# Fourth head's scores of one group per attention turn written to the bank of queries and output tiles in place of the fourth score bank

### Which function is being tuned?

```python
q = _split_heads(Q @ W_q.T); k = _split_heads(K @ W_k.T); v = _split_heads(V @ W_v.T)
scores = jnp.einsum('bhqd,bhkd->bhqk', q, k) / jnp.sqrt(jnp.float32(D_K))
probs = jax.nn.softmax(scores, axis=-1)
out = jnp.einsum('bhqk,bhkd->bhqd', probs, v)
...
x = x + jnp.tanh(g_xattn[0]) * _L0_xattn_ref(_layernorm(x), ctx_1024, ctx_1024, ...)
x = x + jnp.tanh(g_ffn[0]) * _L0_ffn_ref(_layernorm(x), ...)
x = x + jnp.tanh(g_xattn[1]) * _L1_xattn_ref(_layernorm(x), ctx_1024, ctx_1024, mask, ...)
x = x + jnp.tanh(g_ffn[1]) * _L1_ffn_ref(_layernorm(x), ...)
```

### What does the change do?

In one group of each turn, the scores of the fourth head (head 3 of the four) are written to bank w and not to bank s3: in group 2 in all turns of layer 0, and in group 3 in the turns of layer 1 except the last. The function `score_bank` gives each score tile's bank and how often that bank has been used. In layer 0, the scores in w stand ahead of the first of the two `second_norm` transposes into w; in layer 1 they stand behind both merge tiles. The lists of uses of s3 and w follow. A wait of TensorE for the last low part of the keys (`banks_read(pe, 0)`) in turn 0 of layer 0 moves from ahead of the next turn's queries to ahead of scores 2. The number and the sizes of matmuls and exponentials stay as they are.

```diff
@@ -561,19 +561,25 @@
 
     route, merge = lay == 0, lay == 1
     if route:
+        FIFTH = 2
         S = Uses(["score"], ["score"] * 3 + ["bc"] + ["max"] * C + ["score"], ["score"] * 3 + ["bc"])
+        S3 = Uses(["score"], ["score"] * 2 + ["bc"] + ["max"] * C + ["score"], ["score"] * 2 + ["bc"])
         V = Uses(["q"] * 2, ["pv"] * C + ["q"] * 2 + ["o"] * 2, ["pv"] * C + ["o"] * 2)
-        W = Uses(["q"] * 2, ["ln2"] * 2 + ["q"] * 2 + ["o"] * 2, ["ln2"] * 2 + ["o"] * 2, ["ln2"] * 2,
-                 ["q"] * 2 + ["o"] * 2)
+        W = Uses(["q"] * 2, ["score"] + ["ln2"] * 2 + ["q"] * 2 + ["o"] * 2, ["score"] + ["ln2"] * 2 + ["o"] * 2, ["ln2"] * 2,
+                 ["score"] + ["q"] * 2 + ["o"] * 2)
         TB = Uses(["max"] * 8 + ["mt"], ["ln2"] * 2 + ["logits", "chosen", "mt"], ["ln2"] * 2 + ["logits", "chosen"],
                   ["ln2"] * 2 + ["logits", "chosen"], ["mt"])
     else:
+        FIFTH = 3
         S = Uses(["score"], ["score"] * 3 + ["ln1", "bc"] + ["max"] * C + ["score"],
                  ["score"] * 3 + ["bc"])
+        S3 = Uses(["score"], ["score"] * 2 + ["ln1", "bc"] + ["max"] * C + ["score"],
+                  ["score"] * 3 + ["bc"])
         V = Uses(["ln1"] + ["q"] * 2, ["pv"] * C + ["q"] * 2 + ["o"] * 2, ["pv"] * C + ["o"] * 2)
-        W = Uses(["merge"] * 2 + ["ln1"] + ["q"] * 2, ["merge"] * 2 + ["q"] * 2 + ["o"] * 2, ["o"] * 2)
+        W = Uses(["merge"] * 2 + ["ln1"] + ["q"] * 2, ["merge"] * 2 + ["score"] + ["q"] * 2 + ["o"] * 2, ["o"] * 2)
         TB = Uses(["merge"] * 2 + ["ln1"] + ["max"] * 8 + ["mt"], ["merge"] * 2 + ["mt"], [])
     M = Uses(([] if route else ["ln1"]) + ["max"] * 8, ["sum"], ["sum"])
+    SB = (S, S, S, S3)
     XS = 3 if merge else 5
     TQ = T // 4
 
@@ -846,17 +852,26 @@
             dve.wait_ge(xt_hi, C * j + c + 1)
             dve.tensor_tensor(xtl[:, c], xr[:, c], f(xth[:, c]), ALU.subtract).then_inc(xt_lo, 1)
 
+    def score_bank(i, g, b):
+
+        fifth = not (merge and last_turn(i))
+        if g == FIFTH and b == HJ - 1 and fifth:
+            return "w", W.n(i, "score", 0)
+        if g == 0:
+            return f"s{b}", SB[b].n(i, "score", -1)
+        return f"s{b}", SB[b].n(i, "score", g - 1 - (b == HJ - 1 and g > FIFTH and fifth))
+
     def max_bank(i, r, t):
 
         if i is None:
...
@@ -1143,8 +1161,9 @@
             last, tail = last_turn(i), route and not first_turn(i)
 
             def exp(h):
-                g, k = h // HJ, f"s{h % HJ}"
-                act.wait_ge(full[k], (S.n(i, "score", g - 1) if g else S.n(prior(i), "score", -1)) + 1)
+                g = h // HJ
+                k, use = score_bank(i if g else prior(i), g, h % HJ)
+                act.wait_ge(full[k], use + 1)
                 if g >= 2:
                     act.wait_ge(full["v"], V.n(i, "pv", g - 2) + 1)
                 act.activation(pr[:, h % RING, :], bank[k][0:S2, :], ACT.Exp, scale=SCALE)\
@@ -1570,22 +1589,23 @@
 
         def scores(i, j, g):
 
-            use = S.n(i, "score", g - 1)
             if g == 0:
                 pe.wait_ge(k_in, 16 * (j + 1))
                 for k, uses in WV:
                     pe.wait_ge(free[k], uses.n(i, "q", 1) + 1)
             for b in range(HJ):
-                pe.wait_ge(free[f"s{b}"], use)
+                k, use = score_bank(i, g, b)
+                pe.wait_ge(free[k], use)
             for n, rhs in enumerate((qh[:, g], ql[:, g], qh[:, g], mt[:, :])):
                 if g == 0 and n == 3:
                     pe.wait_ge(free["t"], TB.n(i, "mt", 0) + 1)
                 for b in range(HJ):
                     at = slice(b * DK, (b + 1) * DK)
                     lhs = kbd[at, g, b * S2:(b + 1) * S2] if n < 2 else (kl if n == 2 else mpick)[at, g, :]
-                    ins = pe.matmul(bank[f"s{b}"][0:S2, :], lhs, rhs[at], start=(n == 0), stop=(n == 3))
+                    k, _ = score_bank(i, g, b)
+                    ins = pe.matmul(bank[k][0:S2, :], lhs, rhs[at], start=(n == 0), stop=(n == 3))
                     if n == 3:
-                        ins.then_inc(full[f"s{b}"], 1)
+                        ins.then_inc(full[k], 1)
 
         def merge_tile(i, j, t):
 
@@ -1680,7 +1700,8 @@
             def values(g):
 
                 for b in range(HJ):
-                    pe.wait_ge(free[f"s{b}"], (S.n(i, "score", g - 1) if g else S.n(prior(i), "score", -1)) + 1)
+                    k, use = score_bank(i if g else prior(i), g, b)
+                    pe.wait_ge(free[k], use + 1)
                 if g == 0:
                     pe.wait_ge(free["m"], M.n(i, "sum", 0))
                     pe.wait_ge(v_in, 16 * (i + 1))
@@ -1726,6 +1747,8 @@
                 pe.wait_ge(free["t"], TB.n(B - 2, "mt", 0) + 1)
                 pe.wait_ge(free["w"], W.n(B - 2, "o", 1) + 1)
                 after[0].transposes(pe, None, (0, 1))
+            if route and first_turn(i):
+                banks_read(pe, 0)
             scores(i, i, 2)
             values(1)
             if merge and last_:
@@ -1744,8 +1767,6 @@
             if tail:
                 pe.wait_ge(e_lo, 1)
                 logits(i)
-            if route and first_turn(i):
-                banks_read(pe, 0)
             if not last_:
                 queries(i, 0)
             if route and last_:
...
```

More of the change, by code:

```diff
@@ L853, in max_bank @@
             return k, uses.n(None, "max", 2 * r + t // 2)
-        return f"s{t}", S.n(i, "max", r)
+        return f"s{t}", SB[t].n(i, "max", r)
     def turned(i, c):
         if i is not None:
-            return f"s{c}", S.n(i, "ln1", 0)
+            return f"s{c}", SB[c].n(i, "ln1", 0)
         return FOUR[c][0], FOUR[c][1].n(None, "ln1", 0)
@@ L934, in turn @@
                 after[0].load_x(sp, 1)
-                sp.wait_ge(full["s3"], S.n(i, "bc", 0) + 1)
+                sp.wait_ge(full["s3"], S3.n(i, "bc", 0) + 1)
                 after[0].load_weight(sp, 2)
@@ L954, in turn @@
                 for b in range(HJ):
-                    sp.wait_ge(full[f"s{b}"], S.n(i, "score", 2) + 1)
+                    k, use = score_bank(i, C - 1, b)
+                    sp.wait_ge(full[k], use + 1)
+                    if b == HJ - 2:
+                        sp.sem_inc(step, 1)
                 load_keys(sp, i + 1)
@@ L1000, in sync @@
             sp.wait_ge(xn_st, 16 * B)
-            sp.wait_ge(full["s3"], S.n(B - 1, "bc", 0) + 1)
+            sp.wait_ge(full["s3"], S3.n(B - 1, "bc", 0) + 1)
             after[0].load_ahead(sp, 2)
@@ L1192, in turn @@
             for q in range(C):
-                act.wait_ge(free[f"s{q}"], S.n(i, "bc", 0) + 1)
+                act.wait_ge(free[f"s{q}"], SB[q].n(i, "bc", 0) + 1)
                 act.activation(quarter(ath, q), quarter(pvs, q), ACT.Copy).then_inc(a_hi, 1)
@@ L1457, in turn @@
                 k, part_of = f"s{q}", quarter(pvs, q)
-                dve.wait_ge(full[k], S.n(i, "bc", 0) + 1)
+                dve.wait_ge(full[k], SB[q].n(i, "bc", 0) + 1)
                 dve.tensor_tensor(part_of, bank[k][:, :].rearrange("p (g n) -> p g n", g=C), part_of, ALU.mult)\
@@ L1705, in spread @@
                 for g in range(C):
-                    pe.wait_ge(free[f"s{g}"], S.n(i, "bc", 0))
+                    pe.wait_ge(free[f"s{g}"], SB[g].n(i, "bc", 0))
                 pe.wait_ge(free["m"], M.n(i, "sum", 0) + 1)
@@ L1756, in turn @@
                 for g in range(2):
-                    pe.wait_ge(free[f"s{g}"], S.n(i, "bc", 0) + 1)
+                    pe.wait_ge(free[f"s{g}"], SB[g].n(i, "bc", 0) + 1)
                 after[0].gather(pe, 0, 1)
@@ L1799, in tensor @@
             for g in range(2, 4):
-                pe.wait_ge(free[f"s{g}"], S.n(B - 1, "bc", 0) + 1)
+                pe.wait_ge(free[f"s{g}"], SB[g].n(B - 1, "bc", 0) + 1)
             pe.wait_ge(free["v"], V.n(B - 1, "o", 1) + 1)
```

### Where does the old version spend its time?

How to read it: one execution, slowest core, us unless ns; L and a number is a source line. 1 busy time by engine, 2 the same in 40 slices (tenths; PEclk the granted TensorE clock), 3 DMA queues, 4 the chain that set the end, 5 groups by cost and what they waited for, 6 DMA issues and landing times.

```text
span 1326.7 us, 28239 instructions
## 1 busy us (share of the span) xinstructions
PE 1258.9 (95%) x10607; PEld 906.3 (68%) x10607; DVE 885.8 (67%) x1570; ACT 571.2 (43%) x1039; POOL 554.4 (42%) x456
## 2 busy tenths in 40 slices
PE   8999999999999978887989999999998999999998
PEld 7777776777677667621447666766775778888887
DVE  6984787777676546663646766766675977777762
ACT  4345345434542545453562443353336433333331
POOL 3312642454251100000339657856734644444540
PEclk9999999999999979998999999999998999999999
DMA  9765455224411678999983643563323111111101
GB/s 350 225 179 187 154 159 174 101 88 149 141 73 36 208 217 257 321 400 354 400 348 93 222 170 97 174 220 132 121 84 128 64 63 63 63 43 52 63 27 37
DMA packets 126503, 213.59 MB, mean 161 GB/s; under 512 B 27610, under 2 KB 49370, under 8 KB 122332
## 3 DMA queue, kind: packets, MB, share of 16 engines
q1 hardware_dynamic: 126427, 212.57, 47.6%
HBM read 129.92 MB, written 82.62 MB: 160 GB/s over the span
## 4 chain that ended last, share of the span: by engine, by line
PE 77%; DVE 8%; DMA 5%; ACT 4%; issue 3%; SPq 3%; POOL 0%; ACTq 0%; DVEq 0%; POOLq 0%
PE b L157 12%; PE b L158 11%; PE b L159 11%; PE b L1586 5%; PE b L1784 5%; PE b L1785 5%; PE b L1786 5%; PE b L1558 4%; DMA s_rp<-e_chosen 3%; PE b L2080 3%; PE b L1691 3%; PE b L1699 3%; PE b L2098 2%; ACT a_pr L1150 2%; PE b L2114 2%
## 5 line engine op out<-in xcount | busy, mean ns | idle before, releaser
L1150 ACT ACTIVATE a_pr<-b 120x512 f32<-120x512 f32 x252 | 130.2, 603 | 95.1 <-PE b L1586 95.1
L1339 DVE TENSOR_REDUCE a_mx<-b 128x4 f32<-128x480 f32 x256 | 151.9, 651 | 10.4 <-PE b L1558 10.3
L1032 POOL TENSOR_TENSOR a_rp<-a_rp,a_b2s 128x512 f32<-128x512 f32 x96 | 120.5, 1296 | 23.8 <-DMA a_rp<-s_rp 23.8
L1071 POOL TENSOR_TENSOR a_atl<-a_pvs,a_ath 128x512 fp32r<-128x512 f32 x64 | 81.3, 1303 | 81.7 <-ACT a_ath L1194 81.7
L1784 PE MATMUL b<-a_woh,a_ath 128*128 128x512 f32 x256 | 104.6, 409 | 3.1 <-POOL a_atl L1071 3.1
L157 PE MATMUL b<-a_xth,a_wqh 128*128 128x512 f32 x256 | 104.2, 407 | 1.5 <-DVE a_xtl L1314 1.1
L158 PE MATMUL b<-a_xtl,a_wqh 128*128 128x512 f32 x256 | 101.6, 397 | 0.0
L159 PE MATMUL b<-a_xth,a_wql 128*128 128x512 f32 x256 | 101.6, 397 | 0.0
L1786 PE MATMUL b<-a_woh,a_atl 128*128 128x512 f32 x256 | 101.6, 397 | 0.0
L1785 PE MATMUL b<-a_wol,a_ath 128*128 128x512 f32 x256 | 101.5, 397 | 0.0
L1016 POOL TENSOR_TENSOR a_rstd<-a_ve,a_mhalf 128x4 f32<-128x4 f32 x16 | 16.2, 1014 | 190.9 <-DVE a_ve L1261 190.9
(11 more groups left out here) (245 smaller groups left out, 3142.4 us busy)
## 6 DMA issues: line engine op xcount, KB each, us to landing
a_rp<-s_rp SPq DMA_DIRECT2D x128, 256.0 KB, 4.5
s_x<-a_x SPq DMA_DIRECT2D x16, 1024.0 KB, 4.2
s_rp<-e_chosen SPq DMA_DIRECT2D x16, 1024.0 KB, 8.3
s_rp<-e_xc SPq DMA_DIRECT2D x16, 1024.0 KB, 8.4
e_w<-in_w SPq DMA_DIRECT2D x56, 256.0 KB, 4.8
a_xr<-in_x_t SPq DMA_DIRECT2D x8, 1024.0 KB, 6.6
a_x<-in_x SPq DMA_DIRECT2D x8, 1024.0 KB, 10.7
s_xn<-a_xn SPq DMA_DIRECT2D x8, 1024.0 KB, 4.7
```

Source lines behind the costliest of these rows:

```text
L1032: pool.tensor_tensor(rp[:, t, a], rp[:, t, a], b2s[:, :], ALU.add).then_inc(rp_biased, 1)
L1071: pool.tensor_tensor(quarter(atl, q), quarter(pvs, q), f(quarter(ath, q)), ALU.subtract).then_inc(a_lo, 1)
L1150: act.activation(pr[:, h % RING, :], bank[k][0:S2, :], ACT.Exp, scale=SCALE)\
L1339: dve.tensor_reduce(mx[:, t, :, r], bank[k][:, 0:HJ * S2].rearrange("p (a s) -> p a s", a=HJ), AX.X, ALU.max).then_inc(free[k], 1)
```

### What were the times without the change?

| | us |
|---|---|
| median of 3 runs | 1329.21 (1327.96 to 1329.41) |
| the profiled execution's own time | 1328.46 |
| its span in the trace | 1326.7 |
| PE busy | 1258.9 (95%) |
| VectorE (DVE) busy | 885.8 (67%) |
| ScalarE (ACT) busy | 571.2 (43%) |
| GpSimd (POOL) busy | 554.4 (42%) |

### What was expected?

TensorE was taken to bound the attention turns, busy 95% of the span. From 1329.2 us, 5.8 to 6.5 us of waits go and 0.6 us of that is lost between the attentions: 1323.8 us, range 1321.8 to 1327.0 us.

### Faster or slower?

The kernel needs nearly the same time, 0.36% less.

| | before | after |
|---|---|---|
| median, us | 1329.76 (1326.39 to 1336.20, 20 runs) | 1325.57 (1321.29 to 1328.78, 20 runs) |
| ratio | | 0.9964, 95% interval 0.9952 to 0.9976 |
| the profiled execution's own span, us | 1326.7 | 1320.3 |
| PE busy, us | 1258.9 | 1252.8 |

The ratio says 4.8 us less (3.2 to 6.4 us); the two medians stand 4.2 us apart. The two profiled executions stand 6.4 us apart, which is more than the 4.8 us of the ratio: single executions of one kernel differ by up to 10 us.

What follows compares the result with a forecast made beforehand.

Steps and rivals of the forecast that it cites:

- The size per place and their number: Ahead of scores 2 (layer 0) or 3: TensorE's wait for exponentials shrinks 0.36 to 0.41 us at 16 places, 5.8 to 6.5 us.
- The new wait of the transposes into w: Layer 0, ahead of scores 3: transposes into w wait for group 2's fourth exponential, just covered, 0.1 us to spare at most.
- The strongest way to no gain: The w transposes do wait, some 0.8 us in each of seven turns with second_norm, delaying scores 3: 1329.0 us in all.
- What is lost on the way: Between the attentions, stretches wait for transfers and a little of layer 0's 3.2 us may be lost: 0.6 us taken off.
- all other work of the turns moves along: In the attention turns, all work besides the new wait of the w transposes was claimed to move along; no size given.

### Why was the prediction right, and where a term was misplaced?

**The main cause.** In what follows a turn is the work on one batch, scores 0 to 3 are the score matmuls of its four groups of four heads, and layers 0 and 1 are the two attentions. At 16 places TensorE waited for ScalarE's fourth exponential of a group of heads before it could start the next group's scores, because that head's PSUM bank was still being read. With that head's next scores in another bank (w) only the third exponential counts, and 0.37 to 0.38 us go at each of the 16 places, 6.0 us in all, of which 4.8 us reached the measured time. With all of the change in place but the wait for the fourth exponential put back, the kernel took 0.9992 of the time of before (0.9972 to 1.0012); with the change it took 0.9964 (0.9952 to 0.9976). Made in layer 0 alone the change gave 0.9978 (0.9959 to 0.9996), in layer 1 alone 0.9979 (0.9960 to 0.9999).

**The size per place and their number** were forecast as 0.36 to 0.41 us at 16 places, 5.8 to 6.5 us (16 x 0.41 is 6.6 us). Right: from one group of scores to the next 3.40 us became 3.02 us at each of the 16, 6.0 us in all. The gap ahead of the scores' weight loads went from 1.24 to 0.87 us, which leaves 0.03 us over the 0.84 us that the gap has behind such work where nothing is waited for.

**The new wait of the transposes into w**, for the fourth exponential of group 2 in layer 0, was forecast as just covered. Right: the eight transposes ahead of scores 3 take 0.86 us as before, and scores 3 follow 4.02 to 4.06 us behind scores 2, before 4.05 to 4.06 us. The strongest way to no gain, 0.8 us in each of seven turns through this wait, did not come. What is to spare is some 0.15 us, an estimate from the rows after.

**What is lost on the way** was forecast as 0.6 us in the transfers between the two attentions. The size came near by luck, as the place was wrong. The clear loss is in turn 0 of layer 0. Its two places save 0.75 us, and then TensorE waits for the keys of turn 1: 2.7 and 2.8 us in the two profiles with the change in that turn, 1.6, 2.1 and 2.2 us in three without it. The arrival doesn't move with the change. The first matmul on these keys starts 27.67 and 27.76 us behind the turn's scores 0 with it, and 27.30, 27.73 and 27.82 us without it. The trace of before had that wait of 1.6 us among PE's waits; the forecast that all other work of the turns moves along did not hold there. With these keys sent for ahead of the 1.5 MB of turned x and norms the wait was gone, and that turn took 41.0 us with the change and 42.3 us without it; the medians of these two kernels stand 5.9 us apart (1322.45 and 1328.34 us). The 6.0 us of the 16 places less the 0.75 us of this turn leave 5.25 us for the change as it is, of which 4.8 us were measured; the interval (3.2 to 6.4 us) holds both.

**Another loss** of 0.22 us a turn shows in three turns of layer 1 in the profile after: 31.49 us from scores 3 to the next scores 0, before 31.27 us. There TensorE's spread of the reciprocals waits for VectorE's cast of the reciprocals, and the cast takes 0.93 to 0.96 us instead of 0.23 to 0.38 us. The two rows of one turn, before and after:

```profile
834.51 5.11 POOL L1032 TENSOR_TENSOR a_rp<-a_rp,a_b2s 128x512 f32<-128x512 f32 x4
...
836.95 0.23 DVE L1444 CAST a_rx<-a_rs 128x128 fp32r<-128x128 f32 x1
```

```profile
831.06 5.05 POOL L1050 TENSOR_TENSOR a_rp<-a_rp,a_b2s 128x512 f32<-128x512 f32 x4
...
832.72 0.95 DVE L1463 CAST a_rx<-a_rs 128x128 fp32r<-128x128 f32 x1
```

GpSimd's four operations take 1.26 to 1.28 us each. By that one ends at about 837.07 in the first turn, 0.1 us ahead of the cast's end at 837.18, and one at about 833.6 in the second, 0.1 us ahead of its end at 833.67. A cast of 0.7 us (31.25 us for the stretch) costs nothing, and the longer ones cost what they take beyond that: 0.43 us at 1.12 us and 0.59 us at 1.29 us in the kernel before. Whether the change makes long casts likelier is open. In turns 1 to 6 of layer 1 casts over 0.9 us stand in 8 of 18 turns of the three kernels that skip the wait for the fourth exponential there (4, 4 and 0), and in 4 of 24 turns of the four that keep it. No kernel isolated it.

**What else sets the two profiled executions apart**, 6.4 us in all, isn't shown to be the change's. In turn 0 of layer 0 the profile after loses 1.55 us more than the longer wait, to matmuls at the lower granted clock. In turn 1 of layer 1 TensorE waits 1.2 us for keys too:

```profile
PE b L1577 <- DMA a_kbd<-s_kh: 1.2, 1, 1.2
```

None of the six other profiles has that wait, two with the change in that turn among them. On the other side turn 0 of layer 1 is 1.5 us shorter, the stretch between the two layers 1.8 us, and the one behind the last scores 1.0 us. From the last scores of layer 0 to the first of layer 1, a stretch with a DMA share of 0.90 between 460 and 680 us in the profile before, seven profiles have 232.6 to 237.4 us with no order by whether the change was in: 234.3, 236.3 and 233.8 us without it in layer 0 against 232.6, 234.3 and 237.4 us with it, and 235.3 us with layer 1 alone.

### What carries over to other kernels?

Where one engine waits for the last of several buffers that another empties one by one, giving just the last a buffer of its own takes one emptying off the wait; the gain at each place is the gap less the gap of a place without the wait, here 1.24 less 0.84 to 0.87 us, which is less than the 0.52 us that one emptying (an exponential) takes. A gain is lost again at the first wait downstream for something that doesn't move with it, so look behind each place for a transfer that is already waited for. And a change of 0.4% is hard to see in single executions that differ by 0.7%: the distance between two landmarks of the timeline, here 3.40 against 3.02 us, repeats to 0.01 us.

### What did the runs show of the hardware?

**The clock.** In the profile after, TensorE sat idle for 2.84 us ahead of the first matmuls on the keys of turn 1 in layer 0. Behind them seven starts in a row come 0.42 to 0.43 us after the one before instead of 0.23 us, and the granted clock between 145 and 150 us has a mean of 0.74, that is, partly at 1.2 and partly at 2.4 GHz. That costs 1.55 us: from the first matmuls on these keys to the second it takes 5.32 us (143.04 to 148.36), before 3.77 us (142.64 to 146.41). In the profile before the idle time was 1.64 us, and the mean in that stretch 1.00. The Trainium skill's page "TensorE: Matmul & The Clock Gate", section "Part 1: The HAM clock gate", says that there are just these two rates and that the engine's activity decides between them, and the starts agree. Yet with layer 0 alone changed an idle time of 2.7 us had no such matmuls after it (from scores 1 to scores 1 of the next turn 43.1 us, beside 44.7 us), so this isn't a cost that the change has in every execution; how often it comes is open. The windows from 145 to 150 us, before and after (us, PE busy, PEld, DVE, ACT, POOL, clock, DMA share, GB/s):

```profile
145.00:150.00 5.00, 5.00 (x23) 4.12 (x22) 3.69 (x7) 0.60 (x1) 5.00 (x4) 1.00 0.11 26
```

```profile
145.00:150.00 5.00, 5.00 (x18) 3.98 (x18) 2.13 (x5) 0.76 (x2) 5.00 (x5) 0.74 0.11 30
```

**The cast.** One VectorE cast of 128x128 elements takes from 0.23 to 1.36 us in these profiles, by where it falls among GpSimd's operations. The Trainium skill's page "SBUF — State Buffer", section "Who interferes with whom", says that a VectorE instruction in a two-port mode, which a cast can take, and a GpSimd operation shut each other out for a whole instruction, and that the one issued first holds the ports. The four rows above agree: the casts end 0.1 us behind the end of a GpSimd operation. That this cast runs in such a mode no row shows.
